# One attention and expert kernel on one core: reordered passage between the stages, a third routing row spread by TensorE, a reordered end

### What is the reference?

```python
x = x + conv_ref(ln_c(x), w_qkv, w_out, b_out)     # attention over each image's own 1024 pixels
t = to_tokens(x)                                   # (16, 1024, 128)
t = t + ffn_ref(ln_t(t), ...)
x = from_tokens(t, x)

def ffn_ref(x, ...):
    feat = mean(x, axis=0)                         # over the 16 images: needs the last one
    w = softmax(feat @ Wr + br, axis=-1)           # (1024 pixels, 8 experts)
    h = relu(bn(einsum('bfd,edh->bfeh', x, W1) + b1, ...1))
    h = relu(bn(einsum('bfeh,ehk->bfek', h, W2) + b2, ...2))
    y = einsum('bfeh,ehd->bfed', h, Wo) + bo
    return einsum('bfed,fe->bfd', y, w)
```

### Which lines change?

The experts' tiles in SBUF start 224 bytes later. Some waits of TensorE go whose condition another wait already implies. In the passage, the half layers of expert slots 1 and 0 stand at other places, ScalarE makes two of the last image's normalised blocks that GpSimd made, GpSimd's low part of the second image waits for the routing, TensorE spreads a third routing row, the first two weighings read their routing rows in PSUM, and the weighing of slot 4 stands ahead of the low part of slot 5. At the end, layer 2 of the last slot goes to banks of layer 1, its low part for layer 3 is made by VectorE in two halves, the last bias is added four slots earlier in the order, and the output is added and stored in three pieces.

```diff
@@ -74,9 +74,11 @@
     SLOTS = IMAGES * EXPERTS
     L3_LAG = 4
     RING = 4
-    SPREAD = 2
+    SPREAD = 3
     BRIDGED = 6
     EARLY = 4
+    LAST_PIECES = [slice(0, BANK), slice(BANK, BANK + 256), slice(BANK + 256, PIXELS)]
+    MIDDLE = 6
     x1_dram = nc.dram_tensor("x1_scratch", [IMAGES, C, PIXELS], F32, kind="Internal").ap()
     rows_dram = nc.dram_tensor("rows_scratch", [IMAGES, 1, 2 * PIXELS], F32, kind="Internal").ap()
     route_dram = nc.dram_tensor("route_scratch", [EXPERTS, PIXELS], F32, kind="Internal").ap()
@@ -229,7 +232,7 @@
         route = sb("route", [128, CHUNKS, EXPERTS])
         routeT = sb("routeT", [EXPERTS, PIXELS])
         bias_out = x1T[:].rearrange("p n c -> p (n c)")
-        sb("spacer_experts", [128, 16])
+        sb("spacer_experts", [128, 72])
         xs_in = [sb(f"xs_in{p}", [C, PIXELS]) for p in range(2)]
         xs_hi = [sb(f"xs_hi{p}", [C, PIXELS], F32R) for p in range(2)]
         xs_lo = [sb(f"xs_lo{p}", [C, PIXELS], F32R) for p in range(2)]
...
@@ -456,10 +458,6 @@
                 if c:
 
                     pe.wait_ge(m_lo_done, t)
-                    if f:
-                        pe.wait_ge(copy2_done, t - 1)
-                    else:
-                        pe.wait_ge(w1_shifted, 1)
                     add_m(q)
                 if b:
                     add_g(t, p, 0, 0)
...
@@ -523,7 +521,6 @@
                 half = slice(128 * j, 128 * (j + 1))
                 if j == 0:
                     pe.wait_ge(xn_lo_done, t + 1)
-                    pe.wait_ge(copy1_done, IMAGES if at(t, IMAGES - 1) else t + 2)
                 for n in range(2):
                     px = slice(BANK * n, BANK * (n + 1))
                     for w, xs in ((wkT_hi, xn_hi), (wkT_lo, xn_hi), (wkT_hi, xn_lo)):
...
@@ -571,6 +569,14 @@
                                    stop=part is xs_lo[0], skip_group_check=True)
                 return mm
 
+            def half_layer2(n):
+
+                px = slice(BANK * n, BANK * (n + 1))
+                for w, part in ((w_hi, h1_hi[0]), (w_lo, h1_hi[0]), (w_hi, h1_lo[0])):
+                    mm = pe.matmul(z2[:, px], w[:, 1, 0, :], part[:, px], start=w is w_hi and part is h1_hi[0],
+                                   stop=part is h1_lo[0], skip_group_check=True)
+                return mm
+
             def layer1_into(dst, s):
 
                 layer(dst, 0, s, xs_hi[0], xs_lo[0], True, True).then_inc(l1_done, 1)
@@ -586,14 +592,18 @@
                 pe.wait_ge(h1_lo_done, s + 1)
                 if isinstance(s, int) and s <= EARLY:
                     wait(pe, z2_moved, s)
-                else:
+                elif at(s, EARLY + 1):
+                    pe.wait_ge(h2w_done, EARLY)
+                elif not at(s, SLOTS - 1):
                     pe.wait_ge(h2w_done, s)
-                layer(z2, 1, k % EXPERTS, h1_hi[k % 2], h1_lo[k % 2], True, True).then_inc(l2_done, 1)
+                layer(z1[(k + 1) % 2] if at(s, SLOTS - 1) else z2, 1, k % EXPERTS, h1_hi[k % 2], h1_lo[k % 2],
+                      True, True).then_inc(l2_done, 1)
 
             def layer3(s, k, image):
 
                 e, r = (k - L3_LAG) % EXPERTS, (k - L3_LAG) % RING
-                pe.wait_ge(h2_lo_done, s - L3_LAG + 1)
+                if not at(s, SLOTS - 1 + L3_LAG):
+                    pe.wait_ge(h2_lo_done, s - L3_LAG + 1)
                 if isinstance(s, int) and s == L3_LAG:
                     pe.wait_ge(bias_moved, 1)
                 elif e == 0:
@@ -602,6 +612,7 @@
 
                     for n in range(2):
                         px = slice(BANK * n, BANK * (n + 1))
+                        pe.wait_ge(last_low_done, n + 1)
                         for w, part in ((w_hi, h2_hi), (w_lo, h2_hi), (w_hi, h2_lo)):
                             mm = pe.matmul(y[:, px], w[:, 2, e, :], part[r][:, px], start=False, stop=part is h2_lo,
                                            skip_group_check=True)
@@ -619,22 +630,22 @@
                 mm = pe.matmul(p_g[:, 256 + 128 * j:256 + 128 * (j + 1)], wvT[:, half], gT[:, half], start=True, stop=True)
             mm.then_inc(ctx_done, 1)
             pe.wait_ge(x1_done, IMAGES - 1)
+            half_layer1(p_k, 1, 0)
             pe.wait_ge(ctx_moved, IMAGES)
             for j in range(2):
                 mm = pe.matmul(p_g[:, 128 * j:128 * (j + 1)], ctxT[:, j, :], woutT[:, j, :], start=True, stop=True)
             mm.then_inc(y_done, 1)
-            half_layer1(p_k, 1, 0)
+            half_layer1(p_k, 1, 1).then_inc(l1_done, 1)
             pe.wait_ge(y_moved, IMAGES)
             turn_rows(IMAGES - 3)
             for j in range(2):
                 mm = pe.matmul(p_g[:, 256:384], wqkv_sb[:, j, :], y_sb[:, j, :], start=j == 0, stop=j == 1)
             mm.then_inc(m_done, 1)
-            half_layer1(p_k, 1, 1).then_inc(l1_done, 1)
+            pe.wait_ge(copy2_done, IMAGES - 1)
+            half_layer2(0)
             pe.wait_ge(m_lo_done, IMAGES)
             add_m(1)
-
-            pe.wait_ge(copy2_done, IMAGES - 1)
-            layer2(0, 0)
+            half_layer2(1).then_inc(l2_done, 1)
             pe.wait_ge(x1_done, IMAGES)
             turn(p_late, lambda n: x_res[1][:, 128 * n:128 * (n + 1)]).then_inc(x1t_done, 1)
             layer2(1, 1)
...
@@ -668,10 +680,13 @@
             turn(p_late, lambda n: route[:, n, 0:1].to_broadcast([128, 128])).then_inc(spread, 1)
             pe.wait_ge(h1_lo_done, 5)
             turn(p_k, lambda n: route[:, n, 1:2].to_broadcast([128, 128])).then_inc(spread, 1)
+            pe.wait_ge(z2_moved, EARLY)
+            turn(p_tok, lambda n: route[:, n, 2:3].to_broadcast([128, 128])).then_inc(spread, 1)
             pe.wait_ge(routeT_moved, 1)
             for n in range(2):
                 mm = pe.matmul(y[:, BANK * n:BANK * (n + 1)], bo_full[:], routeT[:, BANK * n:BANK * (n + 1)], start=True, stop=True)
             mm.then_inc(bias_done, 1)
+            pe.wait_ge(spread_moved[2], 1)
             layer2(4, 4)
             pe.wait_ge(spread_moved[0], 1)
             layer1_into(p_late, 5)
@@ -794,10 +809,17 @@
                 act.wait_ge(l2_done, s + 1)
                 nc.scalar.copy(z2_early[s], z2).then_inc(z2_moved, 1)
 
+            def keep_spread(e, src):
+
+                act.wait_ge(spread, e + 1)
+                if e < 2:
+                    act.wait_ge(h2w_done, e + 1)
+                nc.scalar.copy(route_all[:, e, :], src).then_inc(spread_moved[e], 1)
+
             def h2_high(s, k):
 
                 r = k % RING
-                act.wait_ge(h2w_done, s + 1)
+                act.wait_ge(h2w_done, s + 2 if at(s, EARLY - 1) else s + 1)
                 wait(act, l3_done, s - RING + 1)
                 nc.scalar.copy(h2_hi[r][:], h2w[r]).then_inc(h2_hi_done, 1)
 
@@ -825,6 +847,12 @@
 
             act.wait_ge(turned, 1)
             nc.scalar.mul(feat_most[:], p_chan, 1.0 / IMAGES).then_inc(feat_most_moved, 1)
+            act.wait_ge(ln_done[1], IMAGES)
+            act.wait_ge(feat_done, IMAGES - 1)
+            for n in range(norm2_split(IMAGES - 1), MIDDLE):
+                ins = nc.scalar.activation(xn2T[:, n, :], xT[:, n, :], ACT.Identity,
+                                           bias=ln[1][:, SHIFT, n:n + 1], scale=ln[1][:, RSTD, n:n + 1])
+            ins.then_inc(norm2_middle, 1)
             h1_high(3, 3)
             z2_out(2)
             h1_high(4, 4)
@@ -835,14 +863,13 @@
             z2_out(3)
             act.wait_ge(routeT_done, 1)
             nc.scalar.copy(routeT[:], y[0:EXPERTS, :]).then_inc(routeT_moved, 1)
-            act.wait_ge(spread, 1)
-            nc.scalar.copy(route_all[:, 0, :], p_late).then_inc(spread_moved[0], 1)
-            act.wait_ge(spread, 2)
-            nc.scalar.copy(route_all[:, 1, :], p_k).then_inc(spread_moved[1], 1)
             h2_high(0, 0)
+            keep_spread(2, p_tok)
+            keep_spread(0, p_late)
             act.wait_ge(bias_done, 1)
             nc.scalar.copy(bias_out, y).then_inc(bias_moved, 1)
             h2_high(1, 1)
+            keep_spread(1, p_k)
             h1_high(5, 5)
             h2_high(2, 2)
             h2_high(3, 3)
@@ -1003,17 +1030,22 @@
             def weigh(s, k):
 
                 e = k % EXPERTS
-                z = z2
+                z, weights = z2, route_all[:, e, :]
                 if isinstance(s, int) and s < EARLY:
                     dve.wait_ge(z2_moved, s + 1)
                     z = z2_early[s]
                 else:
                     dve.wait_ge(l2_done, s + 1)
-                if isinstance(s, int) and s < EXPERTS:
+                    if at(s, SLOTS - 1):
+                        z = z1[(k + 1) % 2]
+                if at(s, 0) or at(s, 1):
+                    dve.wait_ge(spread, s + 1)
+                    weights = (p_late, p_k)[s]
+                elif isinstance(s, int) and s < EXPERTS:
                     dve.wait_ge(*((spread_moved[s], 1) if s < SPREAD else (route_loaded[s], 16)))
```

(51 more changed lines are left out.)

### Where does the old version spend its time?

How to read it: one execution, slowest core, us unless ns; L and a number is a source line. 1 busy time by engine, 2 the same in 40 slices (tenths; PEclk the granted TensorE clock), 3 DMA queues, 4 the chain that set the end, 5 groups by cost and what they waited for, 6 DMA issues and landing times.

```text
span 809.6 us, 12552 instructions
## 1 busy us (share of the span) xinstructions
PE 785.4 (97%) x4082; PEld 652.7 (81%) x4082; DVE 531.2 (66%) x1011; ACT 434.1 (54%) x563; POOL 648.5 (80%) x518
## 2 busy tenths in 40 slices
PE   6999999999998899999999999999999999999997
PEld 4998998999886678888888888888888888888885
DVE  5688787878787556566566665665656656566563
ACT  2575767667665545455454554545545455454542
POOL 5548788887888488888888888888888888888855
PEclk9999999999999999999999999999999999999999
DMA  7124233242521343031130311303213032130100
GB/s 242 54 79 145 92 109 127 78 156 79 209 109 50 116 172 130 1 130 60 71 130 0 130 68 61 130 0 130 80 49 130 0 130 80 49 131 9 44 27 26
DMA packets 22622, 73.09 MB, mean 90 GB/s; under 512 B 2864, under 2 KB 7352, under 8 KB 20544
## 3 DMA queue, kind: packets, MB, share of 16 engines
q1 hardware_dynamic: 22592, 72.71, 25.0%
HBM read 55.76 MB, written 16.94 MB: 90 GB/s over the span
## 4 chain that ended last, share of the span: by engine, by line
PE 65%; DVE 2%; POOL 2%; DMA 1%; issue 0%; ACT 0%; POOLq 0%; SPq 0%; DVEq 0%; ACTq 0%
PE psum L562 63%; DMA route_all<-route_scratch 1%; PE psum L518 0%; POOL xn2T L1151 0%; PE psum L552 0%; POOL h_lo L1175 0%; POOL x_res L1208 0%; POOLq L84 0%; POOL xn_lo L1175 0%; DVE shifted L1068 0%; DVE feat_most L1016 0%; PE psum L660 0%; DVE st L958 0%; DMA route_scratch<-routeT 0%; PE psum L570 0%
## 5 line engine op out<-in xcount | busy, mean ns | idle before, releaser
L1000 DVE SCALAR_TENSOR_TENSOR h_lo<-psum,h_hi 128x1024 fp32r<-128x1024 f32 x128 | 156.7, 1224 | 199.2 <-ACT h_hi L790 199.2
L790 ACT ACTIVATE h_hi<-psum 128x1024 fp32r<-128x1024 f32 x128 | 131.5, 1027 | 249.5 <-PE psum L562 249.3
L1175 POOL TENSOR_TENSOR h_lo<-w_raw,h_hi 128x1024 fp32r<-128x1024 f32 x64 | 155.0, 2423 | 50.1 <-ACT h_hi L802 50.1
L562 PE MATMUL psum<-h_hi,w_hi 128*128 128x512 f32 x384 | 121.7, 398 | 2.2 <-DVE w_raw L1016 1.6
L562 PE MATMUL psum<-h_lo,w_hi 128*128 128x512 f32 x384 | 120.9, 396 | 0.0
L562 PE MATMUL psum<-h_hi,w_lo 128*128 128x512 f32 x384 | 120.0, 393 | 0.0
L1016 DVE SCALAR_TENSOR_TENSOR w_raw<-psum,minus_t,route_all 128x1024 f32<-128x1024 f32 x93 | 118.5, 1274 | 0.0
L1175 POOL TENSOR_TENSOR xn_lo<-feat_most,xn_hi 128x1024 fp32r<-128x1024 f32 x32 | 77.4, 2418 | 38.1 <-ACT xn_hi L802 38.1
L1143 POOL TENSOR_TENSOR ln<-ln,const 128x8 f32<-128x8 f32 x32 | 52.5, 1640 | 53.2 <-DVE ln L984 53.2
L562 PEld LDWEIGHTS psum<-h_hi,w_hi 128*128 128x128 f32 x384 | 71.5, 188 | 21.8 <-issue 3.1
L562 PEld LDWEIGHTS psum<-h_hi,w_lo 128*128 128x128 f32 x384 | 72.1, 188 | 18.0
(11 more groups left out here) (178 smaller groups left out, 1493.9 us busy)
## 6 DMA issues: line engine op xcount, KB each, us to landing
rows<-rows_scratch SPq DMA_DIRECT2D x16, 1024.0 KB, 7.2
route_all<-in_x SPq DMA_DIRECT2D x16, 512.0 KB, 3.8
x_res<-in_x SPq DMA_DIRECT2D x16, 512.0 KB, 3.3
x_scratch<-x_res SPq DMA_DIRECT2D x16, 512.0 KB, 2.8
xs_in<-x_scratch SPq DMA_DIRECT2D x16, 512.0 KB, 4.7
x_res<-x_scratch SPq DMA_DIRECT2D x16, 512.0 KB, 3.3
out<-x_res SPq DMA_DIRECT2D x15, 512.0 KB, 2.6
route_all<-route_scratch SPq DMA_DIRECT2D x6, 512.0 KB, 6.9
```

What stands on the lines that cost most here:

```text
L562: mm = pe.matmul(dst[:, px], w[:, which, e, :], part[:, px], start=first and w is w_hi and part is hi, stop=last and part is lo, skip_grou ...
L790: nc.scalar.activation(h1_hi[r][:], z1[r] if src is None else src, ACT.Relu).then_inc(h1_hi_done, 1)
L1000: nc.vector.scalar_tensor_tensor(out=h1_lo[r][:], in0=z1[r] if src is None else src, scalar=0.0, in1=h1_hi[r][:].bitcast(F32), op0=ALU.max ...
L1175: nc.gpsimd.tensor_tensor(h2_lo[r][:], h2w[r], h2_hi[r][:].bitcast(F32), ALU.subtract).then_inc(h2_lo_done, 1)
```

### How fast was the old version?

| what | value |
| --- | --- |
| time, median of 3 runs | 812.0 us (811.87 to 813.13) |
| time of the profiled execution, its span | 811.38 us, 809.6 us |
| TensorE busy, whole span | 785.4 us (97%) |
| GpSimd, VectorE, ScalarE busy | 648.5, 531.2, 434.1 us |
| TensorE busy in 230 to 260 us and in 260 to 290 us | 27.79 and 25.56 us of 30 |
| granted TensorE clock in those two stretches | 1.00 and 0.94 |
| TensorE busy in 400 to 500 us, 780 to 810 us | 100.00 us of 100, 23.63 us of 30 |
| waits of TensorE after 285 us | 1.6 us for VectorE (2 times), 1.8 us for GpSimd (2 times) |

### What was predicted before the run?

TensorE was taken to set the pace in the steady loop, so time could move only in passage and end. Passage 4.3, end 3.0 and 0.3 sum to 7.6 us: 812.0 becomes 804.4, range 801.4 to 807.8.

### Faster or slower?

The kernel now needs 1.8% less time.

The changed kernel takes 797.71 us (median of 4 runs, 796.95 to 798.25) against 811.93 us for the kernel before (4 runs beside them, 811.26 to 813.13): a ratio of 0.9823, with a 95% interval of 0.9806 to 0.9840. The span of the profiled execution went from 809.6 to 795.1 us.

The account below looks back on a forecast made before the run.

Parts of the forecast that it names:

- the change leaves TensorE's work in the steady loop as it is: Steady expert loop: TensorE sets the pace, hardly waits and keeps its work, so time moves only in passage and end.
- moved tiles and dropped waits: Expert tiles' new SBUF place and TensorE's removed waits: 0.3 us together, as TensorE shows next to no gap there.
- Passage, 4.3 us forecast: Between the two stages: layer 2 of expert 4 some 3 us earlier, plus about 1.3 us of waits behind it.
- The softmax step: Passage: 2.05 us beside GpSimd's split, 0.22 for a like-sized step; with the split after routing the chain gains about 1.8.
- Layer 2 of expert 4: Passage: it should start some 3 us earlier through the softmax chain, transposes, weighings and third routing row.
- a full clock after a shorter pause: Passage: part of an estimated 1.0 to 1.5 us at transposes and first two weighings, which also drop waits for ScalarE's copies.
- 1.3 us of later waits: Passage: TensorE's waits behind layer 2 of expert 4 were to shrink by about 1.3 us.
- the late row: Passage, strongest slower way: row 4 late blocks VectorE, TensorE pauses, clock falls, near 814 us; slower by over 0.2%: 0.02.
- VectorE's softmax step was slow beside GpSimd: Passage: the step took 2.05 us because GpSimd's split of 2.37 us ran beside it.
- End, 3.0 us forecast: Last slots: with the bias earlier and the last low part on VectorE in halves, last matmuls start about 3.0 us sooner.
- The third output piece: Very end: adding and storing the output in three pieces was to about cancel in time.

### Why was the prediction wrong?

The main cause of the measured outcome is the place of the expert tiles in SBUF. With the spacer alone widened in the kernel before, it took 803.86 us instead of 811.52; with the spacer alone put back in the changed kernel, it took 805.57 us instead of 797.71. Both ways that is 7.7 to 7.9 us of the 14.2, and it comes from 2,076 matmuls of the steady loop starting 228.9 instead of 232.8 ns apart: 8.07 us. Why that place makes them faster no run shows.

- **The step that failed: that the change leaves TensorE's work in the steady loop as it is, and that moved tiles and dropped waits bring 0.3 us together, since TensorE shows next to no gap there.** The dropped waits brought up to 0.9 us, the moved tiles 7.7 to 7.9. A trace without gaps says that nothing else holds the engine up; it doesn't say that the engine runs at its best rate. The step from one matmul's start to the next, 232.8 ns, was readable in the trace before, and with the weights' tiles moved by 64 bytes too it fell to 226.7, with no wait in the loop at either. By the Trainium skill, page "TensorE: Matmul & The Clock Gate", section "Part 2: What happens when you issue a matmul", the gap between matmuls of 512 columns at the full clock is about 216 ns. By that figure the step before held an estimated 17 ns for each matmul that no wait accounts for; no placement here came down to it. The same page of the Trainium skill, section "Back-to-back issue gap", has the pace of a stream of weight loads and matmuls set by both; here each matmul has a load of its own, of 188 ns, and no run timed matmuls without loads.
- **Dropped waits: small, but not nothing.** With the waits alone put back three of four executions took 798.5 to 799.2 us (the fourth 808.4) instead of 797.71, and the traces put 0.8 us on nine images of the attention stage. The 0.4 us by which the attention stage reached the passage earlier is no measure of it: in the seven traces without the waits that point lies between 251.6 and 252.6 us.
- **Passage, 4.3 us forecast, 2.9 measured, and 1.0 to 1.5 of that is the clock.** The softmax step went from 2.05 to 0.23 us as forecast. Layer 2 of expert 4 started 3.6 us earlier, where 3 had been forecast, but 0.4 of it was gained ahead of the passage, and the forecast met this number with the help of luck: in the profiled execution before, the granted clock was at half for 3.4 us in the passage, in the one after it wasn't. With only the tiles moved and the old order kept, the clock stayed full up to there, and the layer started 22.4 us after the passage began; it was 24.4 before and is 21.2 with the change. So 2.0 of the 3.2 us gained by then came with the clock and 1.2 with the order. Of eight traces of the reordered passage five have such a fall, and took 45.5 to 45.9 us for it against 47.4 before: with the clock alike the reordering is worth 1.4 to 1.9 us, less than half of the forecast. The forecast had put a part of 1.0 to 1.5 us on a full clock after a shorter pause; but after the same pause of 2.2 us the clock fell in one trace of the old order and stayed full in the other.
- **In the passage, that 1.3 us of later waits would go too, also failed.** Behind that layer TensorE had waited 1.15 us in all (0.15, 0.30 and 0.70), and after the change it waits 2.26. By the trace, the weighing of slot 3, put behind two other steps of VectorE, held up ScalarE's high parts, and these the slots behind. The new order alone is not to blame for the length of this wait: with the old order and the clock full until then TensorE waited 2.98 us there (0.35 and 2.63). The short waits before were short because TensorE was late itself. Nor did the late row, named as the danger, stay away: VectorE idled 1.50 us for the row of expert 4, which by an estimate from the trace (the low part behind it started 0.7 us later than its input was there) made up to 0.7 of the 2.26 us. The wait took a part of the passage's gain only. No run changed the order of the weighings alone.
- **That VectorE's softmax step was slow beside GpSimd** agrees with the Trainium skill, page "SBUF — State Buffer", section "Who interferes with whom": the two share a port pair that one holds at a time, and a VectorE instruction with at most one SBUF input, outside its two-port modes, stays clear of it. By that rule, the trace agrees a second time: the weighing of slot 3, with both inputs in SBUF, took 2.67 us beside GpSimd, those that read layer 2 in PSUM 1.27.
- **End, 3.0 us forecast, 3.2 measured less 0.2 given back behind the last matmul.** Some 0.2 of the 3.2 is the faster step: with the tiles alone put back the end took 19.71 us instead of 19.54. TensorE's waits there fell from 2.7 us to 0.25, as the bias ahead of time, the free banks and VectorE's halves were meant to do; no run took the three apart. The third output piece was to cancel, and the time behind the last matmul's start grew by 0.2 us.

### What carries over to other kernels?

Where one engine is busy throughout, divide its time by its instructions and compare that step between versions of the kernel: it can hold a cost that no wait shows. Then try placements: a spacer of 64 bytes is a change of one line, and between the best and the worst of the places tried with the changed kernel's instructions lay 13.0 us (792.58 against 805.57). Fix the placement before judging reorderings, because any new small tile moves all that lie behind it. And compare two traces of a passage only after a look at the granted clock in each: here a fall of the clock that comes and goes was worth 2.0 us at a point where the new order was worth 1.2.

### What did the runs show of the hardware?

- The step of back-to-back matmuls (512 columns, each with its own weight load, full granted clock) depends on SBUF addresses: 232.8 ns with weights, attention and expert tiles at 128, 192 and 224 mod 256 bytes; 232.2 at 128, 192, 0; 228.9 at 128, 192, 192 and at 0, 64, 64; 229.0 at 128, 192, 128; 226.7 at 192, 192, 192. The instructions were those of the changed kernel each time, and 232.8 and 228.9 ns were also seen with those of the kernel before. Other engines work beside TensorE in all of them, so whether the rate comes from TensorE's own reads or from meeting theirs stays open.
- The mean of 228.9 ns is three steps that take turns through the whole loop: 231.7, 225.8 and 229.2 ns. With the satisfied waits of the attention stage put back the same three stand one place further along, at the same addresses and the same mean. So a single step is not tied to the pair of tiles it is between; with weights, attention and expert tiles at 192 all steps are 226.5 to 226.9 ns.
- The Trainium skill, page "SBUF — State Buffer", section "SBUF: two separate sides", holds that TensorE never waits on another engine at SBUF. No run here tells whether it does: none timed TensorE alone.
- One program can run at two rates: with all tiles 64 bytes further, four executions took 796.6 to 797.6 us and one 807.6, that one with 233.3 ns from matmul to matmul from 300 us to 780 us throughout.
- Satisfied waits in TensorE's order are not free: 126.60 to 126.68 us for nine images of the attention stage in the three traces that have them, 125.76 to 125.97 in the seven that don't.
- The granted clock of the same instructions differs from one execution to the next. In the trace before it stood at half, 1.2 of 2.4 GHz, for 3.4 us from 270.8 us on, just after a wait of 2.16 us; with only the tiles moved it stayed full after the same wait of 2.17 us and fell at 287.1 us, after one of 2.63. Among the eight traces of the reordered passage it fell in five, at 265 to 267 us, where the last wait of TensorE over 0.25 us had been one of some 0.45. Those took 45.5 to 45.9 us for the passage and the other three 44.3 to 44.6, though the instructions are the same. What decides it is not shown.
